# Linear attention's work spread over more engines, causal attention's projections as row halves, and a new order of turns

## What was changed

In linear attention VectorE scales and biases only the first 64 columns of each projection pair; ScalarE scales the other 64, and GpSimd adds their bias. GpSimd also does the last addition, which writes h2. TensorE transposes a group one step earlier. In causal attention the zero-padded weights w_img are gone: each of q, k and swapped k is projected by two matmuls on 64 rows, one into each of two banks, and its evictions follow as two in a row. The scaled weights w_in are made on ScalarE. The value tile has three buffers. The order of turns is new: b's step 2, c's first six turns, and then the remaining steps of b in pieces of one to three turns between pieces of c.

```diff
+        def add_bias(t):
+            for j in range(2):
+                pool.wait_ge(S["second_scaled"], 4 * t + (2 * j + 2))
+                second = QKV[t % 3][:, 2 * j:2 * j + 2, :, 64:128]
+                b = bias[:].rearrange("p (b c) -> p b c", b=4).unsqueeze(1).broadcast_to([128, 2, 4, 64])
+                nc.gpsimd.tensor_tensor(second, second, b, ALU.add).then_inc(S["second_ready"], 1)
+
+        def add_values(t, u):
+            pool.wait_ge(S["o1_ready"], t + 1)
+            pool.wait_ge(S["voh_ready"], t + 1)
+            nc.gpsimd.tensor_tensor(h2[t][:], O1[:], VOH[u % 2][:], ALU.add).then_inc(S["h2_ready"], 1)
+
         def step(t, u):
             if has(t - 1):
                 scale(t - 1, (u + 3) % 4)
             yield
+            if has(t):
+                add_bias(t)
             yield
+            if has(t - 2):
+                add_values(t - 2, u)
...
         def squares(t, u):
-            act.wait_ge(S["qkv_ready"], 8 * t + 8)
+            act.wait_ge(S["qkv_ready"], 4 * t + 4)
+            act.wait_ge(S["second_ready"], 2 * t + 2)
             wait(act, "scaled_ready", 2 * t)
             nc.scalar.activation(by_half(Q2[:]), QKV[t % 3][:, :, 0, :], ACT.Square).then_inc(S["sq_ready"], 1)
...
+
+        def scale_second(t):
+            act.wait_ge(S["rstd_ready"], t + 1)
+            wait(act, "voh_ready", t - 2)
+            wait(act, "kv_mm", t - 2)
+            for j in range(2):
+                act.wait_ge(S["qkv_mm"], 2 * t + (j + 1))
+                for h in range(2):
+                    q = 2 * j + h
+                    nc.scalar.activation(QKV[t % 3][:, q, :, 64:128],
+                                         projected(t, j, 1)[:, 256 * h:256 * h + 256].rearrange("p (b c) -> p b c", b=4),
+                                         ACT.Copy, scale=RSTD[:, 2 * q + 1:2 * q + 2]).then_inc(S["second_scaled"], 1)
...
             roots(t, u)
+            if has(t):
+                scale_second(t)
             yield
             if has(t - 1):
...
+            for freed in ("qkv_ready", "second_scaled"):
+                wait(pe, freed, 2 * j if t == 0 else 4 * t if t == 1 else 4 * (t - 1) + 2 * j + 2)
             for h in range(2):
                 for i in range(2):
                     r = slice(64 * i, 64 * i + 64)
...
         def step(t, u):
-            if has(t):
+            if t == 0:
                 transpose_in(t, u)
             if has(t - 2):
                 products(t - 2, (u + 2) % 4)
@@ -1034,6 +1066,9 @@
             yield
             if has(t - 2):
                 fold_output(t - 2)
+            if has(t + 1):
+                transpose_in(t + 1, u + 1)
+            if has(t - 2):
                 outputs(t - 2)
 
...
         def scale_projections(t, u):
             dve.wait_ge(S["sd1_ready"], t + 1)
+            wait(dve, "second_scaled", 4 * t)
             nc.vector.reciprocal(RSTD[:], SD1[:]).then_inc(S["rstd_ready"], 1)
             dve.wait_ge(S["rstd_ready"], t + 1)
             wait(dve, "voh_ready", t - 2)
@@ -1093,13 +1129,12 @@
             for j in range(2):
                 dve.wait_ge(S["qkv_mm"], 2 * t + (j + 1))
                 for h in range(2):
-                    for i in range(2):
-                        q = 2 * j + h
-                        nc.vector.scalar_tensor_tensor(
-                            QKV[t % 3][:, q, :, 64 * i:64 * i + 64],
-                            projected(t, j, i)[:, 256 * h:256 * h + 256].rearrange("p (b c) -> p b c", b=4),
-                            RSTD[:, 2 * q + i:2 * q + i + 1], bias[:].rearrange("p (b c) -> p b c", b=4),
-                            ALU.mult, ALU.add).then_inc(S["qkv_ready"], 1)
+                    q = 2 * j + h
+                    nc.vector.scalar_tensor_tensor(
+                        QKV[t % 3][:, q, :, 0:64],
+                        projected(t, j, 0)[:, 256 * h:256 * h + 256].rearrange("p (b c) -> p b c", b=4),
+                        RSTD[:, 2 * q:2 * q + 1], bias[:].rearrange("p (b c) -> p b c", b=4),
+                        ALU.mult, ALU.add).then_inc(S["qkv_ready"], 1)
 
         def fold_norms(t):
...
 
-        def finish(t, u):
+        def finish(t):
             dve.wait_ge(S["out_mm"], t + 1)
             dve.wait_ge(S["rq_ready"], t + 1)
             wait(dve, "h2_ready", t)
             nc.vector.tensor_tensor(tiles(O1[:]), tiles(pOUT[:]), each(RQ[:]), ALU.mult).then_inc(S["o1_ready"], 1)
-            dve.wait_ge(S["o1_ready"], t + 1)
-            dve.wait_ge(S["voh_ready"], t + 1)
-            nc.vector.tensor_tensor(h2[t][:], O1[:], VOH[u % 2][:], ALU.add).then_inc(S["h2_ready"], 1)
 
         def step(t, u):
...
             yield
             if has(t - 2):
                 fold_norms(t - 2)
-                finish(t - 2, u)
             if has(t - 1):
                 query_norms(t - 1, (u + 1) % 2)
+            if has(t - 2):
+                finish(t - 2)
 
         yield
...
@@ -1165,7 +1198,6 @@
         return csb[:, C_C[name]:C_C[name] + width]
 
     w_in = sb("w_in", [128, 3 * 128 + 64])
-    w_img = sb("w_img", [128, 2, 3 * 128])
     ident_b = sb("ident_b", [128, 128], BF16)
...
     def scalar(act):
-        act.wait_ge(S["consts_loaded"], 64)
-        nc.scalar.activation(ident_b[:], c("ident", 128), ACT.Copy).then_inc(S["prep_act"], 1)
-        for k, half in enumerate(mask_raw):
-            nc.scalar.activation(mask_b[:, k], half[:], ACT.Copy).then_inc(S["prep_act"], 1)
-        act.wait_ge(S["prep_pool"], 4)
+        def prepare():
+            act.wait_ge(S["consts_loaded"], 64)
+            for a, b in ((384, 448), (0, 128), (128, 256), (256, 384)):
+                nc.scalar.activation(w_in[:, a:b], wsb[:, C_W["w_in"] + a:C_W["w_in"] + b], ACT.Copy,
+                                     scale=w("ln1_w", 1)).then_inc(S["prep_act"], 1)
+            nc.scalar.activation(ident_b[:], c("ident", 128), ACT.Copy).then_inc(S["prep_act"], 1)
+            for k, half in enumerate(mask_raw):
+                nc.scalar.activation(mask_b[:, k], half[:], ACT.Copy).then_inc(S["prep_act"], 1)
+            act.wait_ge(S["prep_pool"], 5)
 
         def squares(t, u):
...
         def copy_v(t, u):
             act.wait_ge(S["v_mm"], t + 1)
-            wait(act, "pv_mm", 3 * (t - 1))
-            nc.scalar.activation(VT[u % 2][:, :, :, 0:16], pA[:, 0:256].rearrange("p (q g f) -> p q g f", q=4, g=4),
+            wait(act, "pv_mm", 3 * (t - 2))
+            nc.scalar.activation(VT[t % 3][:, :, :, 0:16], pA[:, 0:256].rearrange("p (q g f) -> p q g f", q=4, g=4),
                                  ACT.Copy).then_inc(S["vt_ready"], 1)
 
...
+                if n == 5 and t == -2:
+                    prepare()
                 if n == 4 and has(t - 2):
                     router_exp(t - 2)
...
     def tensor(pe):
         pe.wait_ge(S["consts_loaded"], 64)
-        pe.wait_ge(S["prep_act"], 3)
...
             transpose_four(pB, UR[u % 2], "ut_mm")
 
         def use_v(t):
+            if t == 0:
+                pe.wait_ge(S["prep_act"], 4)
             pe.wait_ge(S["urt_ready"], t + 1)
-            wait(pe, "kc_ready", 2 * t)
+            wait(pe, "ks_ready", 2 * t)
             wait(pe, "rl_ready", t - 2)
             for q in range(4):
                 last = nc.tensor.matmul(pA[:, 64 * q:64 * q + 64], URT[:, 128 * q:128 * q + 128], w_in[:, 384:448], start=True, stop=True)
             last.then_inc(S["v_mm"], 1)
 
-        def project(dst, i, which, done):
-
-            nc.tensor.matmul(dst[:], w_img[:, i, 128 * which:128 * which + 128], URT[:], start=True, stop=True).then_inc(S[done], 1)
-
-        def use_q0(t):
-            project(pB, 0, 0, "q_mm")
-
-        def use_q1(t):
+        def project(which, done):
+
+            for dst, r in ((pB, slice(0, 64)), (pA, slice(64, 128))):
+                last = nc.tensor.matmul(dst[:], w_in[r, 128 * which:128 * which + 128], URT[r, :], start=True, stop=True)
+            last.then_inc(S[done], 2)
+
+        def use_q(t):
             pe.wait_ge(S["vt_ready"], t + 1)
-            project(pA, 1, 0, "q_mm")
+            project(0, "q_mm")
 
         def use_wo(t):
             pe.wait_ge(S["yt_ready"], 2 * t + 2)
@@ -1533,27 +1573,20 @@
                 last = nc.tensor.matmul(pB[:, 64 * k:64 * k + 64], YT[half][:, o:o + 128], w("wo", 64), start=True, stop=True)
             last.then_inc(S["wo_mm"], 1)
 
-        def use_k0(t):
+        def use_k(t):
             pe.wait_ge(S["qc_ready"], 2 * t + 2)
-            project(pA, 0, 1, "k_mm")
-
-        def use_ks0(t):
             wait(pe, "x1_ready", t - 1)
-            project(pB, 0, 2, "k_mm")
-
-        def use_k1(t):
-            pe.wait_ge(S["kc_ready"], 2 * t + 1)
-            project(pA, 1, 1, "k_mm")
-
-        def use_ks1(t):
-            pe.wait_ge(S["ks_ready"], 2 * t + 1)
-            project(pB, 1, 2, "k_mm")
+            project(1, "k_mm")
+
+        def use_ks(t):
+            pe.wait_ge(S["kc_ready"], 2 * t + 2)
+            project(2, "k_mm")
 
```

(57 more changed lines are left out.)

## The computation

```python
h = tok(x)                                   # patch tokens, h1:  [128, 256, 64]
h = h + linear_attention(layernorm(h))       # h2
h = h + ffn(layernorm(h))                    # causal attention, then experts

# linear attention
q, k, v = split(x @ W_qkv + b_qkv)           # q and k are centred
k2 = l2norm(k*k / (sum(k*k) + eps), tokens);  q2 = l2norm(q*q / (sum(q*q) + eps), channels)
out = (v + q2 @ (k2.T @ v) / sqrt(N)) @ W_out + b_out

# causal attention, 4 heads of 16, 2 key heads, 256 tokens
h = rmsnorm(x);  q, k, v = h @ wq.T, h @ wk.T, h @ wv.T
q = q*cos + rotate_half(q)*sin;  k = k*cos + rotate_half(k)*sin
x = x + softmax(causal(q @ k.T / 4)) @ v @ wo.T
# then router, top 2 of 8 experts, gated feed-forward
```

## Baseline

| | |
|---|---|
| measured before | 591.62 us |
| the profiled execution: its own time / its span on core 4, the slowest | 593.64 / 591.8 us |
| spans of the eight cores | 582.9 to 591.8 us |
| TensorE busy | 500.4 us (85%) |
| VectorE busy | 388.7 us (66%) |
| ScalarE busy | 309.7 us (52%) |
| GpSimd busy | 256.4 us (43%) |
| TensorE busy from 290 to 365 us | 72.39 of 75 us, mean granted clock 0.79 |
| L1514, causal attention's q and k projections | 24 matmuls in 48 records, median 595 ns, 1222 ns at the slowest |
| L1098, linear attention's scaling on VectorE | 32, median 477 ns |

### One profiled run, no edit

One profiled execution on the slowest core, in us unless ns is written; L12 is line 12 of the kernel. 1 busy time (PEld: TensorE's weight loads), 2 busy tenths in 40 slices (PEclk: granted clock), 3 DMA queues, 4 the chain that ended last, 5 costly groups with the idle time before them and its releaser, 6 DMA issues. The chain is left out here.

```text
span 591.8 us, 11216 instructions; the slowest of 8 cores (582.9 to 591.8 us)
## 1 busy us (share of the span) xinstructions
PE 500.4 (85%) x4064; PEld 288.2 (49%) x4076; DVE 388.7 (66%) x755; ACT 309.7 (52%) x688; POOL 256.4 (43%) x238
## 2 busy tenths in 40 slices
PE   1787988988889666648899899999985989999997
PEld 0343554545444335643766666757662434444443
DVE  2655888988999786766448448487655585454543
ACT  3676677867744323420347437557574435443442
POOL 0046667567222022231125326365656375655551
PEclk9999999999999785865679679999976999999999
DMA  8960033030000002000200000103900137575510
GB/s 234 340 221 2 1 144 133 13 143 1 3 1 3 0 2 87 1 1 0 75 0 2 1 1 1 37 2 73 197 9 0 44 75 156 137 155 118 119 37 19
DMA packets 17175, 38.29 MB, mean 65 GB/s; under 512 B 6624, under 2 KB 6880, under 8 KB 16096
## 3 DMA queue, kind: packets, MB, share of 16 engines
q1 hardware_dynamic: 17120, 37.57, 23.9%
HBM read 34.29 MB, written 1.18 MB: 60 GB/s over the span
## 5 line engine op out<-in xcount | busy, mean ns | idle before, releaser
L2041 PE MATMUL bank<-h,d_wsb 64*128 64x512 f32 x176 | 89.7, 636 | 12.3 <-DVE d_hidden L2099 9.4
L1998 ACT ACTIVATE d_silu<-bank 128x512 f32<-128x512 f32 x88 | 52.4, 597 | 78.9 <-PE bank L2042 70.2
L1253 POOL TENSOR_TENSOR c_pr<-c_pr,c_rsum 128x512 f32<-128x512 f32 x48 | 50.3, 1049 | 82.3 <-DVE c_rsum L1648 82.0
L1350 ACT ACTIVATE c_pr<-bank,c_mx 128x128 f32<-128x128 f32 (+1 forms) x128 | 52.3, 422 | 54.0 <-DVE c_mx L1641 53.9
L2042 PE MATMUL bank<-d_gate_slots,d_wsb 64*128 64x512 f32 x128 | 67.0, 646 | 0.0
L2099 DVE TENSOR_TENSOR d_more_hidden<-d_silu,bank 128x512 f32<-128x512 f32 x56 | 38.2, 686 | 34.9 <-ACT d_silu L1998 34.5
L1641 DVE TENSOR_REDUCE c_mx<-bank 128x2 f32<-128x512 f32 (+1 forms) x48 | 32.6, 684 | 38.9 <-PE bank L1446 25.8
L630 DVE TENSOR_TENSOR a_prod<-bank,a_q 128x512 f32<-128x512 f32 x64 | 43.8, 685 | 15.5 <-PE bank L534 15.0
L388 ACT ACTIVATE a_wbc<-bank 128x512 f32<-128x512 f32 x64 | 34.6, 593 | 35.2 <-PE bank L556 35.2
L2041 PEld LDWEIGHTS bank<-h,d_wsb 64*128 64x128 f32 x176 | 30.1, 191 | 46.2 <-DVE d_hidden L2099 18.9
L638 DVE TENSOR_TENSOR a_vw<-bank,a_wbc 128x512 f32<-128x512 f32 x64 | 43.4, 678 | 4.1 <-ACT a_wbc L388 1.9
(11 more groups left out here) (245 smaller groups left out, 1165.8 us busy)
## 6 DMA issues: line engine op xcount, KB each, us to landing
a_x<-in_x SPq DMA_DIRECT2D x4, 2048.0 KB, 13.2
d_gate_slots<-gate_lines SPq DMA_DIRECT2D x16, 512.0 KB, 9.0
a_early<-in_x SPq DMA_DIRECT2D x3, 2048.0 KB, 29.3
d_gate_slots<-gate_lines SPq DMA_DIRECT2D x16, 252.0 KB
a_early<-in_x SPq DMA_DIRECT2D x4, 512.0 KB, 11.0
h<-c_ft SPq DMA_DIRECT2D x16, 128.0 KB, 2.4
d_gate_slots<-gate_lines SPq DMA_DIRECT2D x8, 168.0 KB
d_wsb<-in_wd SPq DMA_DIRECT2D x1, 1056.0 KB, 5.6
```

The source lines that it names most:

```text
L1253: nc.gpsimd.tensor_tensor(p, p, each(RSUM[n % 4][:, 0:segments], 512 // segments), ALU.mult).then_inc(S["probs_ready"], 1)
L1350: last = nc.scalar.activation(PR[n % 4][:, o], pS[n % 3][:, o], ACT.Exp, bias=MX[n % 3][:, b:b + 1], accum_out=SUM[n % 4][:, b:b + 1])
L1998: nc.scalar.activation(SG[k][:], pH1[own(t, n)][:], ACT.Silu).then_inc(S["silu_ready"], 1)
L2041: nc.tensor.matmul(pH1[own(t, n)][:], wsb[gate_rows, cols], F2[u][gate_rows, :], start=True, stop=True)
```

## On the chip

The kernel now needs 5.3% more time.

The changed kernel takes 622.51 us (median of 4 runs, 621.54 to 623.32); the kernel before takes 592.25 us beside it. The ratio is 1.053 (95% interval 1.047 to 1.059): slower by about 30 us, where 18.5 us less were forecast. Ratios are of undisturbed executions alone, so they can differ a little from the ratio of two medians.

The account below looks back on a forecast made before the run. Before full causal attention nothing was held saturated; the order of turns set the length. Order 10 us, VectorE's relief 2 and projections 6.5 make 18.5: 591.6 - 18.5 = 573 us, range 562 to 585.

Parts of the forecast that it names:

- evictions that no longer alternate with matmuls: Causal attention's projections: a cost, priced at 1.5 us a group together with the query projection's earlier wait.
- a query projection that waits for the value copy a turn earlier: Causal attention's projections: a cost, within the same 1.5 us a group as the evictions that no longer alternate.
- its case for the other side: In-order engines block on linear attention's steps within causal attention, and row halves lose their gain: about 596 us; slower 0.04.
- Ten us from the order: Before full causal attention: of some 14 us standing in line, the new order of turns hides 10 us.
- two from the relief of VectorE: Linear attention: VectorE hands half its scalings and the last addition to ScalarE and GpSimd, 1 us in each of two groups.
- two from the first group's paired projections: Causal attention's first group: overlapping 64-row matmuls shorten the projections in TensorE's chain, net 2 us.
- The pairs' gain: Causal attention's later groups: six matmuls become three overlapping pairs, some 3 us less a group, net 1.5 us.

## Afterwards

### Why the prediction was wrong

**The main cause.** The new places of causal attention's projections put two waits on TensorE for each group that it projects. The query pair waits 1.2 us (0.5 at the low clock) for ScalarE's copy of the values, because it is issued one turn earlier than the old second query matmul. The transposes and the next group's scores wait about 1.3 us in all (0.8 in the first group) for the keys' last eviction and rotation, which moved one turn later on VectorE. Behind such waits TensorE's granted clock falls to 1.2 GHz, on the slowest core for 27 and 41 us at a stretch. Averaged over the eight cores the scores' stage spent 109.5 us at 1.2 GHz instead of 24.7, and grew from 142.9 to 183.2 us. Two runs show it together. The changed kernel with both waits removed, by moving the keys' work a turn earlier and the query pair a turn later, with the same paired 64-row matmuls and nothing added, took 588.7 us instead of 622.5. With every matmul left in its new place and the waits filled with redundant ones it took 598.0.

**With 64-row pairs either wait is enough.** With the query's wait alone removed the kernel took 620.2 us, with the key's alone removed 619.0. With 128-row matmuls in the same pairs the query's wait of 1.2 us is not enough: that kernel, in which the key's wait shrank to 0.4 us behind the first group, took 599.5 us, and one of its cores held the full clock from 299 to 422 us. So the shorter matmuls have a part in the loss; no run had both waits at full length with 128-row ones. Whether their rows or the smaller amount of work make the clock easier to lose is open. A wait may also delay the clock's return: from the same idle place at 330 us it came back after 38 us with the query's wait still there, and after 14 us with both gone. That the wait is what delays it is argued, not shown.

**The size fits the clock.** 84.8 us more at half the clock, on an engine that is busy nearly all the time, are worth 42.4 us; the stage grew by 40.3. It began 11.1 us earlier, so it ended 29.2 us later, and the kernel is 30.3 us slower. The Trainium skill, "TensorE: Matmul & The Clock Gate", section "HAM oscillation — how this bites in real kernels", takes the lost time as half of the throttled time; this trace agrees. Its section "A second HAM failure mode: psum-queue depth-cycling" tells of short idle times between groups of matmuls that make the clock go up and down; the falls behind waits of 1.2 to 1.5 us agree.

**The step that failed.** The prediction saw both points, evictions that no longer alternate with matmuls and a query projection that waits for the value copy a turn earlier, and priced them by their own length alone, 1.5 us a group for the two. Their length was 2.5 us at the full clock (1.2 and 1.3), so already this was 1 us short; and their main price, the clock, was put at nothing: 84.8 us more at 1.2 GHz, worth about 42 us. The same holds for its case for the other side, 596 us, with the order worth nothing and over 1 us lost a group: it too let the waits cost only themselves. The profile before had the sign. A mean clock of 0.79 from 290 to 365 us, in a stage where TensorE is busy 72.4 of 75 us, means that half the speed was lost for part of that time, and on two of the eight cores such a fall, of 17 us, followed an idle time of 1.5 us. On core 4 of the kernel before:

```profile
331.19 0.66 PE L1460 MATMUL bank<-c_csb,c_pr 128*128 128x128 f32 x2 [1.46 <-ACT c_pts L1358]
```

```profile
303.80:331.00 27.20, 25.65 (x178) 16.00 (x179) 21.38 (x47) 15.90 (x52) 12.42 (x13) 1.00 0.01 1
331.20:348.00 16.80, 16.44 (x75) 11.00 (x77) 4.45 (x10) 7.41 (x33) 3.81 (x4) 0.50 0.01 1
```

**The order of turns brought the scores forward and gave nothing at the end.** Ten us from the order, two from the relief of VectorE and two from the first group's paired projections were forecast before the first scores; the first maximum came 11.1 us earlier (289.7 to 278.6). With the old projections put back it came earlier still, at 275.9, so the two us of the pairs were not there. That kernel, with the new order and the relief, took 588.9 us, ratio 0.998, no difference that can be measured. Its scores began 13.8 us earlier, and their stage took 10.3 us longer, with 18.1 us more at 1.2 GHz. On six of its eight cores the clock was up only at 307 to 309 us (302 to 308 in the kernel before), so the earlier start was mostly spent at half speed. On the other two it was up at 295 and 297 us, and they ended at 572.5 and 574.8 us, 8 to 10 us ahead of the fastest core of the kernel before. So the forecast gain of the order is there on single cores, and the slowest core sets the time. With only the order put back in the changed kernel the time was the same too (622.0 us). Why the clock rises later on most cores was not tried.

**The pairs' gain was small even without the waits.** About 3 us a group were forecast. With both waits gone, the third group's stretch, wholly at full clock on all cores, took 35.8 us against 37.0 before, and the pairs' kernel as a whole was level with the one that kept the old projections (588.7 and 588.9 us).

**Rivals.** That two 64-row matmuls at once starve the clock by themselves, or that too little array work is left in a group whatever the waits, is refuted by the run without waits; that the shorter matmuls have a part in it is not, as the 128-row pairs show. Filling the waits with redundant matmuls and transposes gave 598.0 us: 24.5 us faster than the changed kernel, for more work. That the new order of turns sets off the falls of 27 and 41 us is refuted from both sides, by the old projections in the new order (588.9 us) and the new projections in the old order (622.0 us).

### What to carry to other kernels

When TensorE bounds a stage, a new wait on it is not priced by its length: look at the granted clock behind the waits that are already there, and count the stretch that would run at 1.2 GHz. Look at all cores, as the slowest sets the time. Pairing matmuls also pairs their evictions and moves them in the turns of the other engines; check for each consumer that its operand is ready when the faster TensorE gets there, and move the producer earlier before the matmuls are made shorter. Work started earlier but at the low clock is worth less than the timeline promises: here scores that began 13.8 us earlier ended only 3.5 us earlier (13.8 - 10.3).

### What the runs showed of the hardware that was not expected

- With paired 64-row matmuls, waits of 1.2 to 1.5 us were followed by up to 55 us at 1.2 GHz (27 and 41 us on the changed kernel's slowest core, 24 and 55 us with only the key's wait left). Not each such wait had a fall behind it: in the kernel before, an idle time of 1.5 us had one on two of eight cores, and on core 0 of the changed kernel the query's wait of 1.17 us at 388 us had none.
- Being busy did not bring the clock back. With 64-row matmuls issued one at a time four of the eight cores stayed at 1.2 GHz to about 387 us, one of them busy for 108.3 of 109 us, while the other four were up at 320 to 323 us. With 128-row ones in the same places all were up at 295 to 309 us. Where the changed kernel fell for 41 us, it was busy for all of them.
- The eight cores run the same program on the same amount of data, and their clocks still differ: in the changed kernel cores 0, 2 and 4 had one long fall from about 326 to 364 us, where the other five had two short ones (3 and 7 us) and fell again at about 366 us.
